# A twelfth gate-and-up pair by seven half-size products, and a new order of the VectorE and ScalarE lists beside pairs 1 to 3

**Profile.** How to read it: one execution, slowest core, us unless ns; L and a number is a source line. 1 busy time by engine, 2 the same in 40 slices (tenths; PEclk the granted TensorE clock), 3 DMA queues, 4 the chain that set the end, 5 groups by cost and what they waited for, 6 DMA issues and landing times.

```text
span 239.8 us, 2901 instructions
## 1 busy us (share of the span) xinstructions
PE 234.1 (98%) x1076; PEld 195.2 (81%) x1076; DVE 176.8 (74%) x213; ACT 135.5 (57%) x189; POOL 1.2 (0%) x5
## 2 busy tenths in 40 slices
PE   7799999999999999999999999999999999999995
PEld 7798878888887888888888888888888888888884
DVE  4988989996989679799999994887863452523054
ACT  5499888797999789985475541631513131322000
POOL 1000000000000000000000000000000000000000
PEclk9999999999999999999999999999999999999999
DMA  5999901586288946635612202110330660000045
GB/s 185 405 413 404 379 13 35 173 295 200 87 297 277 374 165 203 222 96 209 206 72 77 89 9 79 21 69 0 87 90 0 198 240 0 3 0 0 0 162 188
DMA packets 12509, 36.09 MB, mean 151 GB/s; under 512 B 1360, under 2 KB 2384, under 8 KB 12496
## 3 DMA queue, kind: packets, MB, share of 16 engines
q1 hardware_dynamic: 12352, 35.92, 42.6%
q10 hardware_dynamic: 144, 0.00, 0.0%
HBM read 33.82 MB, written 2.10 MB: 150 GB/s over the span
## 4 chain that ended last, share of the span: by engine, by line
PE 86%; DVE 5%; DMA 3%; ACT 3%; SPq 1%; issue 1%; DVEq 0%
PE psum L473 15%; PE psum L477 15%; PE psum L475 15%; PE psum L570 10%; PE psum L569 10%; PE psum L568 10%; DMA ring<-in_m 3%; DVE hidden L918 2%; PE psum L395 2%; PE psum L394 2%; PE psum L454 2%; PE psum L453 2%; PE psum L396 2%; PE psum L455 2%; DVE y_low L902 1%
## 5 line engine op out<-in xcount | busy, mean ns | idle before, releaser
L569 PE MATMUL psum<-w_low,y_high 128*128 128x512 f32 (+1 forms) x114 | 43.9, 385 | 0.0
L570 PE MATMUL psum<-w_high,y_low 128*128 128x512 f32 (+1 forms) x114 | 43.9, 385 | 0.0
L568 PE MATMUL psum<-w_high,y_high 128*128 128x512 f32 (+1 forms) x114 | 43.9, 385 | 0.0
L1065 DVE TENSOR_TENSOR y_low<-hidden,y_high 128x1024 fp32r<-128x1024 f32 x14 | 17.0, 1223 | 25.5 <-ACT y_high L771 25.3
L771 ACT CAST y_high<-hidden 128x1024 fp32r<-128x1024 f32 x14 | 14.7, 1054 | 35.0 <-PE psum L570 35.0
L473 PE MATMUL psum<-y_high,w_high 128*128 128x512 f32 x88 | 34.4, 391 | 0.0
L475 PE MATMUL psum<-y_low,w_high 128*128 128x512 f32 x88 | 34.3, 390 | 0.0
L477 PE MATMUL psum<-y_high,w_low 128*128 128x512 f32 x88 | 34.2, 389 | 0.0
L473 PE MATMUL psum<-y_high,plain_w_high 128*128 128x512 f32 x66 | 25.8, 391 | 0.0
L477 PE MATMUL psum<-y_high,plain_w_low 128*128 128x512 f32 x66 | 25.7, 389 | 0.0
L475 PE MATMUL psum<-y_low,plain_w_high 128*128 128x512 f32 x66 | 25.7, 389 | 0.0
(11 more groups left out here) (108 smaller groups left out, 402.2 us busy)
## 6 DMA issues: line engine op xcount, KB each, us to landing
ring<-in_m SPq DMA_DIRECT2D x34, 512.0 KB, 4.6
ring<-in_w SPq DMA_DIRECT2D x9, 512.0 KB, 3.8
hidden<-in_w SPq DMA_DIRECT2D x6, 512.0 KB, 12.8
scratch<-in_w SPq DMA_DIRECT2D x5, 512.0 KB, 4.1
hidden<-in_x SPq DMA_DIRECT2D x4, 512.0 KB, 6.0
scratch<-in_x SPq DMA_DIRECT2D x1, 2048.0 KB, 10.0
out<-scratch SPq DMA_DIRECT2D x7, 256.0 KB, 2.0
hidden<-in_cond_w SPq DMA_DIRECT2D x2, 128.0 KB, 2.2
```

The lines of the kernel that those rows point to most:

```text
L568: nc.tensor.matmul(dst, h_high, w_high[:, w_set, m], start=start, stop=False, skip_group_check=part)
L569: nc.tensor.matmul(dst, h_high, w_low[:, w_set, m], start=False, stop=False, skip_group_check=part)
L570: return nc.tensor.matmul(dst, h_low, w_high[:, w_set, m], start=False, stop=stop, skip_group_check=part)
L1065: nc.vector.tensor_tensor(h_part(y_low, u), hidden_of(u).rearrange("p (h t) -> p h t", h=2), h_part(y_high, u).bitcast(F32), ALU.subtract)\
```

**Starting point.**

| what | value |
|---|---|
| median of three runs | 241.26 us (241.12 to 241.54) |
| the profiled execution | 241.54 us, span in the trace 239.8 us |
| TensorE busy | 234.1 us (98%) |
| VectorE busy | 176.8 us (74%) |
| ScalarE busy | 135.5 us (57%) |
| granted TensorE clock | 1.00 throughout |

**Reference program.**

```python
def _binary_diff_weight(w, base):
    d = w - base
    coeff = jnp.mean(jnp.abs(d))
    return base + coeff * jnp.sign(d)

W1 = _binary_diff_weight(w1, mean_w1)      # (1792, 512); W3 the same, W2 (512, 1792)
h_in = einsum('bct,bcd->bdt', x, cond_weights[itok])   # x (32, 32, 512): 1024 tokens of 512
gate = h_in @ W1.T
up = h_in @ W3.T
out = x + (silu(gate) * up) @ W2.T         # all in float32
```

**Patch.** Pair 2 moves from `CLASSIC` to `SEVEN`: 48 matmuls on full tiles become 42 in seven products. The only classic pair left is pair 1, whose four groups are issued one by one: (0,0), (0,1), (1,0), then p1 of pair 2, (1,1), then p5, p6 and p3 of pair 2. VectorE and ScalarE take on the sums, the fork, the keeping and the c12 and c22 of pair 2, and their lists beside pairs 1 to 3 are put in another order: `absorb(0)` comes behind `sums_low(3)`, absorbs 1 and 2 go to step 3, 3 and 4 to step 4. At step 6 `mean(up)` is issued behind p5 in place of ahead of it, and the list of VectorE has `plain_low(7)` ahead of `sums(7)`; that of ScalarE has `plain_high(7)` behind `abs_of_diff(7)`.

```diff
@@ -42,7 +42,7 @@
 
 
 
-    CLASSIC = [1, 2]
+    CLASSIC = [1]
     SEVEN = [q for q in range(1, 2 * PAIRS) if q not in CLASSIC]
 
 
@@ -57,7 +57,7 @@
     BLOCKS = 14
 
 
-    ABSORBED = ({4: 4, 5: 6, 6: 7, 7: 8, 8: 10, 9: 11, 10: 12, 11: 13}, {4: 5, 7: 9})
+    ABSORBED = ({3: 1, 4: 3, 5: 5, 6: 7, 7: 8, 8: 10, 9: 11, 10: 12, 11: 13}, {3: 2, 4: 4, 5: 6, 7: 9})
 
     W1_CHUNKS = [(u * UNIT, PAIR) for u in range(0, TILES - 2, 2)] + [
         ((TILES - 2) * UNIT, UNIT),
@@ -306,9 +306,10 @@
                     sp.wait_ge(t_added, 1)
                 elif r == 1:
                     sp.wait_ge(plain_low_ready, 1)
+                    sp.wait_ge(sums_ready, 3)
                 elif r == 2:
                     sp.wait_ge(plain_low_ready, 2)
-                    sp.wait_ge(sums_ready, 3)
+                    sp.wait_ge(sums_ready, 6)
                 else:
                     sp.wait_ge(sign_done, r - 2)
                     sp.wait_ge(abs_done, r - 2)
@@ -386,17 +387,6 @@
                 nc.tensor.matmul(bank, mean_of[:], abs_sum[:, phase, 0:parts], start=True, stop=True)\
                   .then_inc(mean_summed, 1)
 
-            def whole(dst, w_set, column, half):
...
-
             def early_base(u):
 
                 pe.wait_ge(early_low_ready, u + 1)
@@ -435,35 +425,24 @@
                                                 stop=(k == KT - 1))
                     last.then_inc(early_sign_summed, 1)
 
-            def first_pair():
-
-                for t in range(2):
+            def first_pair(t, half):
+
...
-
-            def classic(q, group):
-
-                t, half = group // 2, group % 2
-                if group == 0:
-                    pe.wait_ge(plain_low_ready, q - 1)
-                if half == 0:
-                    pe.wait_ge(classic_drained, 2 * CLASSIC.index(q) - 1 + t)
-                whole(psum[:, STEP_BANKS[t] + half, :], q % 2, t * UNIT, half).then_inc(classic_summed, 1)
+                dst = psum[:, STEP_BANKS[t] + half, :]
+                for k in range(KT):
+                    if t == 0 and half == 0 and k % 2 == 0:
+                        pe.wait_ge(first_low_ready, k // 2 + 1)
+                    n = slice(t * UNIT + k * P, t * UNIT + (k + 1) * P)
+                    b = half * KT + k
+                    nc.tensor.matmul(dst, w_high[:, 1, n], y_high[:, b, :], start=(k == 0), stop=False)
+                    nc.tensor.matmul(dst, w_high[:, 1, n], y_low[:, b, :], start=False, stop=False)
+                    last = nc.tensor.matmul(dst, w_low[:, 1, n], y_high[:, b, :], start=False, stop=(k == KT - 1))
+                last.then_inc(classic_summed, 1)
 
             def product(dst, high, low, part, b, start):
 
@@ -538,11 +517,10 @@
 
             def first_step(q):
 
+                first_pair(1, 0)
                 p1(q)
-                classic(q - 1, 1)
+                first_pair(1, 1)
                 p5(q)
-                classic(q - 1, 2)
-                classic(q - 1, 3)
                 p6(q)
                 p3(q)
 
@@ -550,9 +528,11 @@
 
                 p1(q)
                 p7(q - 1)
-                if q in (PAIRS - 1, 2 * PAIRS - 1):
-                    mean(q // PAIRS + 1, PAIRS)
+                if q == 2 * PAIRS - 1:
+                    mean(down, PAIRS)
                 p5(q)
+                if q == PAIRS - 1:
+                    mean(up, PAIRS)
                 p2(q - 1)
                 p6(q)
                 p4(q - 1)
@@ -620,8 +600,8 @@
             early_sign(0)
             early_base(1)
             early_sign(1)
-            first_pair()
-            classic(2, 0)
+            first_pair(0, 0)
+            first_pair(0, 1)
             first_step(SEVEN[0])
             for q in SEVEN[1:]:
                 step(q)
@@ -708,10 +688,8 @@
 
             def plain_high(q):
                 act.wait_ge(full_ready, q - 1)
-                if q == 2 or q == SEVEN[0]:
+                if q == SEVEN[0]:
                     act.wait_ge(early_sign_summed, 4)
-                elif q in CLASSIC:
-                    act.wait_ge(classic_summed, 4 * CLASSIC.index(q) - 4)
                 elif q in SEVEN:
                     if nth(q) >= 3:
                         act.wait_ge(p4_summed, nth(q) - 2)
@@ -724,14 +702,16 @@
 
             def sums_high(q):
                 act.wait_ge(sums_ready, 3 * (nth(q) + 1))
-                if q - 2 in CLASSIC:
-                    act.wait_ge(classic_summed, 4 * (CLASSIC.index(q - 2) + 1))
+                if q == 2:
+                    act.wait_ge(early_sign_summed, 4)
+                elif q == 3:
+                    act.wait_ge(classic_summed, 4)
                 else:
                     act.wait_ge(p7_summed, nth(q) - 1)
                 nc.scalar.copy(w_high[:, q % 2, :], comb).then_inc(sums_high_ready, 1)
 
             def classic_silu(q, t):
-                act.wait_ge(classic_summed, 4 * CLASSIC.index(q) + 2 * (t + 1))
+                act.wait_ge(classic_summed, 2 * (t + 1))
                 nc.scalar.activation(hidden_of(2 * q + t).rearrange("p (h t) -> p h t", h=2),
                                      psum[:, STEP_BANKS[t]:STEP_BANKS[t] + 2, :], ACT.Silu)\
                   .then_inc(classic_drained, 1)
@@ -759,6 +739,11 @@
 
             def silu_straight(q):
                 act.wait_ge(p4_summed, nth(q) + 1)
+                if q == 2:
+                    act.wait_ge(t_low_ready, 1)
+                elif q == 3:
+                    act.wait_ge(t_low_ready, 3)
+                    act.wait_ge(t_added, 4)
                 nc.scalar.activation(of_both(q, 0), banks_ab(q), ACT.Silu).then_inc(gate_drained, 1)
 
             def hidden_high(u):
@@ -825,53 +810,45 @@
             w1_signs(2)
             early_silu(0)
             plain_high(2)
+            t_high(0, T1)
             w1_signs(3)
-            signs(0)
-            t_high(0, T1)
             classic_silu(1, 0)
+            early_silu(1)
+            sums_high(2)
+            t_high(1, T2)
+            w1_signs(4)
             plain_high(3)
-            early_silu(1)
-            t_high(1, T2)
+            fork(2)
+            t_high(2, T3)
+            keep_p5(2)
+            w1_signs(5)
+            keep_u2(2)
             sums_high(3)
             classic_silu(1, 1)
-            t_high(2, T3)
-
-
-            w1_signs(4)
-            abs_of_diff(0)
-            fork(3)
-            plain_high(4)
-            signs(1)
-            abs_of_diff(1)
-            act.wait_ge(t_low_ready, 1)
-            act.wait_ge(t_added, 2)
-            classic_silu(2, 0)
-            w1_signs(5)
-            keep_p5(3)
-            signs(2)
-            sums_high(4)
-            keep_u2(3)
-            classic_silu(2, 1)
             t_high(3, T4)
-            abs_of_diff(2)
-            w1_signs(6)
-            signs(3)
+            signs(0)
+
 
             first, second = ABSORBED
             for q in SEVEN[1:]:
+                late = q == PAIRS - 1
+                if q > SEVEN[1] and q - 2 < PAIRS:
+                    silu_straight(q - 2)
+                fork(q)
+                if not late:
+                    plain_high(q + 1)
                 if q == SEVEN[1]:
-                    fork(q)
-                    plain_high(q + 1)
-                    abs_of_diff(3)
-                elif q - 2 < PAIRS:
-                    silu_straight(q - 2)
-                if q > SEVEN[1]:
-                    fork(q)
-                    plain_high(q + 1)
+                    w1_signs(6)
+                    abs_of_diff(0)
+                    keep_p5(q)
                 if q in first:
                     signs(first[q])
-                keep_p5(q)
-                if q + 1 in SEVEN:
+                if q > SEVEN[1]:
+                    keep_p5(q)
+                if late:
+                    abs_of_diff(first[q])
+                    plain_high(q + 1)
+                if q + 1 in SEVEN and not late:
                     sums_high(q + 1)
                 if q - 1 < PAIRS:
                     silu_crossed(q - 1)
@@ -879,7 +856,9 @@
                     hidden_high(0)
                     hidden_high(1)
                 keep_u2(q)
-                if q in first:
+                if late:
+                    sums_high(q + 1)
+                if q in first and not late:
                     abs_of_diff(first[q])
                 if q in second:
                     signs(second[q])
@@ -1027,7 +1006,11 @@
                 dve.wait_ge(u2_kept, i + 1)
                 dve.wait_ge(p3_summed, i + 1)
                 if i == 0:
+                    dve.wait_ge(t_added, 2)
+                    dve.wait_ge(t_low_ready, 1)
+                elif i == 1:
                     dve.wait_ge(t_added, 4)
+                    dve.wait_ge(t_low_ready, 3)
                 dst = crossed(q)[:, 0, :] if q < PAIRS else kept(q)[:, 0, :]
                 nc.vector.tensor_tensor(dst, bank_c(q), kept(q)[:, 0, :], ALU.add).then_inc(c12_ready, 1)
 
@@ -1132,48 +1115,45 @@
```

(41 more changed lines are left out.)

**Forecast.** The prediction took TensorE to bound the kernel where the change acts, as long as VectorE's and ScalarE's lists keep up. It summed 241.26 - 1.36 + 1.9 + 0.2 = 242.0 us, with a range of 239.9 to 243.2.

**Effect.** Change in run time: +0.72%.

The changed kernel takes 243.19 us (median of 4 runs, 242.88 to 243.77) against 241.21 us before. The ratio is 1.0072 with a 95% interval of 1.0055 to 1.0090: slower by 1.3 to 2.2 us. The quotient of the two medians, 1.0082, lies in the same interval. Its profiled execution took 243.77 us, with a span of 242.0 us, at a granted clock of 1.00 throughout.

What follows compares the result with a forecast made beforehand.

Steps and rivals of the forecast that it cites:

- Six matmuls less, 1.36 us: On TensorE, 6 matmuls of pair 2 leave the path at 0.227 us each, so 1.36 us go.
- VectorE's list would reach the last of pair 3's partial sums too late: On VectorE, c22(3) begins near 67.4 us and ends near 68.0, while TensorE would want it at 66.2.
- Waits of 1.9 us beside pairs 3 and 4: TensorE waits about 1.9 us in all, in pieces, at keep_p5(3), plain_low(4), keep_u2(3), fork(4) and c22(3).
- 0.2 us for the turn from gate to up: At the turn to up, where plain_high(7) stands behind abs_of_diff(7), 0.2 us of waits are added.
- The other way that was named: Both lists stay just ahead of TensorE, 6 matmuls gained whole, 239.9 us; chance of faster by over 0.2%: 0.28.

**Why the prediction was right on the direction and short on the size.**

**The main cause of the slower kernel** is that pair 2's block sums and partial results land on VectorE and ScalarE just where both are nearly full. The loss is read in the stretch from pair 1's first matmul to the mean of the down weights. TensorE, which before had no wait of note there, waits 2.76 us more and has only 1.36 us less to do. With three of VectorE's and three of ScalarE's instructions cut to a quarter, and the order at the turn to up put back, TensorE had one stop of note left, of 0.48 us, and the stretch took 115.25 us against 116.07 before and 117.47 changed. So the waits took the gain; the matmuls outside the stops kept their pace, 0.2273 us each against 0.2269. That it is the amount of work and not the new order beside pairs 1 to 3 is shown for one exchange only (keep_p5(3), below). The rest is argued from the starts: ahead of the last of pair 3's partial sums, c22(3), pair 2 puts 3.6 us on VectorE (its sums 1.53, their low part 1.14, c12 and c22 1.19, less 0.27 for a shorter plain_low), and the order 0.4 (sums(5) 1.52 in, one absorb 1.14 out). No run put that order back.

**Six matmuls less, 1.36 us: right.** The run just named shows it: its stops and slow restarts hold 0.63 us more than those of the kernel before, and its stretch without them is 114.62 us, while 116.07 - 1.36 is 114.71.

**VectorE's list would reach the last of pair 3's partial sums too late: right, to 0.1 us.** The forecast was that c22(3) ends 34.5 us after the first matmul of pair 1; it ended 34.45 after it (68.56 - 34.11), although TensorE wanted it 32.7 after it. The closeness is in part luck. Three of the added instructions were counted by their recorded length (1.23, 0.68 and 0.68 us) and not by the distance of starts (1.14, 0.60 and 0.60), 0.25 too much, and 2.3 us of VectorE's idle time were to be used up where 2.0 were; the two errors nearly cancel.

**Waits of 1.9 us beside pairs 3 and 4: right in sum, 1.78 us.** The forecast named five results of the two lists for which TensorE would wait. Four showed a stop: keep_p5(3) 0.64 us, keep_u2(3) 0.45, fork(4) 0.29, all three on ScalarE and each with a slow restart of about 0.11 behind it, and VectorE's c22(3) with little beyond its restart. The fifth, VectorE's plain_low(4), lay hidden behind the others. Which engine the trace names depends on which list happens to end last. When keep_p5(3) was put ahead of two long instructions of ScalarE, the stop moved to VectorE's plain_low(4), and the stretch stayed at 117.43 us. Shortening ScalarE alone took 0.34 us from this loss, and shortening VectorE alone 0.78; both were short of room. The Trainium skill (Perfetto Trace Analysis, Optimization Strategy) advises to find the gaps on the engine that sets the pace, see by the semaphore what blocks it, and make that dependency start sooner or end faster. Here the stops lead to ScalarE three times ahead of c22(3), and the run that relieved ScalarE alone gave back only 0.34 us there: the advice holds once it is followed back through both lists, not for the engine that a stop names first.

**0.2 us for the turn from gate to up: the step that failed.** Behind the mean of up, where this order acts, 0.98 us were lost. The forecast put a small wait on the new order by itself, which has plain_high(7) behind abs_of_diff(7), and carried no lag of the lists to it. They had not caught up: ScalarE ran without a gap from 56 us until silu_straight(4), which frees the bank for the mean of up, ended at 84.69 us. That is 50.58 us after pair 1's first matmul, against 48.55 in the kernel before. The new order alone, put into the kernel before, cost 0.27 us, so the sized term was about right for what it meant; 0.71 us more come from the order and the lag together. In the changed kernel the mean stands one product later, VectorE stands idle for 1.56 us ahead of plain_low(7), waiting for ScalarE's plain_high(7), where it was 0.90 with the new order alone; it makes sums_low(7) at 92.03 us, and c22(6) is 0.76 us late with a restart of 0.11. With the old order put back the lag was paid elsewhere, in 1.12 us of waiting at the mean itself, and the stretch was 117.67 us. So the new order at the turn softened the lag by 0.2 us in this kernel, while in the old one it costs 0.27.

**The sum.** 1.36 us gained and 2.76 lost make 1.40 us in the stretch, against 0.74 forecast for the whole kernel. The medians differ by 1.98 us, with an interval of 1.3 to 2.2 that holds 1.40; 243.19 us lies just inside the upper end of the range, 243.2. In the two profiled executions, 241.54 and 243.77 us, the difference of 2.23 is 1.40 in the stretch, 0.62 ahead of it, 0.01 from the mean of down to the last matmul, and 0.20 behind the start of that. The part ahead of pair 1, whose instructions nobody changed, varies: pair 1 began at 33.49 us before, at 34.11 in the changed kernel's trace, and between 33.02 and 35.31 in the other six, the latest in a trace whose first 30 us had a mean granted clock of 0.94. From the start of the last matmul to the end of the execution it is 4.75 and 4.74 us in the two kernels with pair 2 on full tiles, and 4.90 to 5.00 in the six with pair 2 in seven products; the cause of that is open, and the forecast has no term for it. In the six later runs, with 4 or 10 executions each beside 19 or 25 of the kernel before, the medians and the stretches differ from the kernel before by amounts that agree within 0.33 us; the kernel with keep_p5(3) put first, which has the changed kernel's stretch within 0.04 us, is 1.58 us slower in the median. So part of the 1.98 us is probably the scatter of four executions each, which is not settled.

**The other way that was named**, both lists just ahead of TensorE and 239.9 us, did not come: it needed idle time that VectorE did not have. The added work used up 2.0 of its 2.6 us, and c22(3) was still 1.8 us later than TensorE, unhindered, would have wanted it.

**What to carry to other kernels.**

When a change takes work from the engine that sets the end and puts sums on the engines beside it, add the new list of each from a point where it is on time up to the last result wanted, in starts and not in busy shares: here that sum gave the lateness to 0.1 us, while VectorE's average of 74% hid it. Follow the lag to the next place where everything must be done, such as a mean over all tiles; an engine that runs without a gap does not catch up before it. A stop that moves when the list is reordered, with the total unchanged, says that this piece of the order is not the cause; to show that the amount is, take work away, as was done here on both engines at once.

**What was not expected of the hardware.**

A stop of TensorE costs more than the lateness of its input: the first matmul behind it is recorded at 0.50 us instead of 0.39, and the second starts 0.34 us behind the first instead of 0.227, about 0.11 us for each stop, whether of 0.07 us or of 0.84, between the first matmul of pair 1 and the mean of the down weights. The weight load differs there. In these rows of all engines in the changed kernel, the load for the matmul at 58.40 starts at 58.17, and the load for the one at 59.27 only with it:

```profile
58.17 0.19 PEld L456 LDWEIGHTS psum<-y_high,plain_w_low 128*128 128x128 f32 x1
58.40 0.40 PE L456 MATMUL psum<-y_high,plain_w_low 128*128 128x512 f32 x1
59.27 0.19 PEld L452 LDWEIGHTS psum<-y_high,w_high 128*128 128x128 f32 x1 [0.91 <-ACT scratch L730]
59.27 0.50 PE L452 MATMUL psum<-y_high,w_high 128*128 128x512 f32 x1 [0.47 <-ACT scratch L730]
59.38 0.19 PEld L454 LDWEIGHTS psum<-y_low,w_high 128*128 128x128 f32 x1
59.61 0.40 PE L454 MATMUL psum<-y_low,w_high 128*128 128x512 f32 x1
```

The Trainium skill (TensorE: Matmul & The Clock Gate, Step-by-step: what each phase is for) says that weight loads are pulled ahead of matmuls in flight, so that the next tile's weights load while this one runs. The trace agrees for the stream (58.17 is 0.23 us ahead of 58.40) and shows no such lead at the restart. The ends of matmuls are modelled, so that this is what makes the 0.11 us is an inference. The granted clock was 1.00 through all these stops. Behind the mean, a small matmul, the restart is less: in the kernel with the old order put back, TensorE stood for 1.12 us ahead of it, and the second large matmul behind it came 0.32 us after the first.
